# Selective scan: GpSimd makes the products h*C of two units in one instruction, and three PSUM slots rotate over 96 groups in place of 32

## Chip, core and metric

The kernel runs on one core of a Trainium2 chip. The metric is the device time of one execution in microseconds (us). The engines are TensorE (PE, with PEld for its weight loads), VectorE (DVE), ScalarE (ACT), GpSimd (POOL) and SyncE (SP), which issues most DMAs. Each runs its own queue of instructions in order and waits on semaphores.

## The reference, cut to what matters

A small hybrid network on images of 96 channels and 56 x 56 pixels, 16 of them: a gated inverted residual block, a vision Mamba block with its MLP, and two layers of Fourier mixing with a quantized MLP. The change lies in the Mamba block's selective scan over L = 3136 positions, in K = 4 directions, with 192 channels and N = 16 states:

```
u_t  = dt_t * x_t
h_n,t = exp(dt_t * A_n) * h_n,t-1 + u_t * B_n,t       (for each state n)
y_t  = sum over n of  h_n,t * C_n,t
```

B and C are one row per state, direction and image, the same for all channels. The kernel must give this for every channel, direction and image.

## The kernel before, in words

The program is a chain of phases with a barrier of all engines between them; each phase keeps its intermediates in SBUF and PSUM and passes its results through DRAM. `scan_phase` (L1270) is the one that the change touches.

**Tiling.** The 4 x 192 channel rows of an image are packed into three sets j of 2 x 128 partitions. One *turn* k of the phase is one image and one set (T = 3 x 16 = 48 turns), and has two directions d (forwards, backwards). In each direction the 3136 positions are cut into NSC = 4 chunks of SC = 784, and a chunk is scanned for each of the 16 states. One chunk and one state is a *unit*; a direction has S = 64 units, four units are a *group* (G = 16 for a direction, 32 for a turn). In a group the units have roles: FIRST, BY_POOL, SECOND, THIRD.

**Work of a unit.** PE replicates the row of B over 128 partitions by a matmul with a selection matrix, into one of three slots of `psB` (L1417). For the roles FIRST, SECOND and THIRD, DVE multiplies u into the slot (L1523) and ACT writes the decay exp(dt * A) into `da` (L1477). For BY_POOL, ACT first copies the replicated B from PSUM to `bsb` (L1465), POOL multiplies u into it (L1565), and ACT writes the decay into a slot of `psB`. DVE then scans (L1542) into `h[:, n]`. POOL multiplies h by C (L1573) in the ring `hc` of 16 units, which SP fills by DMA with rows of C replicated over the partitions, four units at a time (L1388). PE adds the product up into `psY` by a matmul with the identity (L1430). After 16 states ACT copies the sum to `y` (L1487) and stores it; in the backward direction the forward sum is first put back into `psY` (L1427).

**Order.** The order is written out by hand, for each engine as a function `group`:
- DVE: times_b of FIRST and SECOND, scan of FIRST, scan of BY_POOL, times_b of THIRD, scan of SECOND, scan of THIRD.
- ACT: copy of B for BY_POOL, copy of `psY` at a chunk's end, decays of FIRST, BY_POOL, SECOND, THIRD.
- POOL: times_b, then the products of the units 4g-2 and 4g-1 (SECOND and THIRD of the group before), then of 4g and 4g+1 (FIRST and BY_POOL of this one), each once its scan is done.
- PE: replication for BY_POOL, the adding up of unit 4g-5, replications for FIRST and for SECOND, adding up of 4g-4 and 4g-3, replication for THIRD, adding up of 4g-2. Each adding up waits for POOL's product.

**Slots.** `slot(g, role)` (L1314) gives the slot of a role; `turn_of` (L1312) rotates it by one with each group, and `freed_by` (L1318) finds which scan last used the slot, on which PE or ACT waits. 32 is not divisible by 3, so that `turn_of` gives group 31 the rotation 2 in place of 1. In groups 0 to 30 the copy's slot is the one that BY_POOL held one group back; in group 31 it is the one that THIRD held.

**Loop.** `by_groups` (L1338) writes out turn 0 and puts one turn into the body of a hardware loop with 47 passes (L1354), for each engine but SP, whose loop goes by images. In the body the semaphore values are computed in registers.

Of the kernel before, what the change touches and what calls it, by code (L numbers as in the profile page):

```python
# [11 lines left out]
ALU = mybir.AluOpType  # L12
# [27 lines left out]
def after(q):  # L40

    return q + 1 + AHEAD
# [1227 lines left out]
def scan_phase(nc, B, dt_dram, u_dram, b_dram, bc_dram, a_dram, sel_dram, w, y_dram):  # L1270


    with Phase(nc, "scan") as p:
# [33 lines left out]
        y_rows = y_dram.rearrange("b j p l -> (b j) p l")  # L1307

        G = S // 4
        PG = 2 * G  # L1310
        FIRST, BY_POOL, SECOND, THIRD = range(4)
        turn_of = [g % 3 for g in range(PG - 1)] + [2]  # L1312

        def slot(g, role):  # L1314

            return (turn_of[g % PG] + {FIRST: 0, BY_POOL: 2, SECOND: 1, THIRD: 0}[role]) % 3

        def freed_by(g, at):  # L1318

            for back in range(0 if at == THIRD else 1, 4):  # L1320
                for role in (THIRD, SECOND, BY_POOL, FIRST):
                    if (back > 0 or role < at) and slot(g - back, role) == (slot(g, SECOND) if at == -1 else slot(g, at)):
                        return 4 * back - role
            raise AssertionError

        def freed(k, d, g, at):

            return after((2 * k + d) * S + 4 * g - freed_by(d * G + g, at))

        def multiplied(k, d, g, role):  # L1330

# [74 lines left out]
        @block.tensor  # L1406
        def _(pe):
            pe.sem_inc(b_ready, AHEAD)
            pe.sem_inc(hc_used, AHEAD)
            pe.wait_ge(const, 16)  # L1410

            def replicate_b(k, d, g, role, out):
                i = 4 * g + role
                c, n = i // NS, i % NS
                t0 = span(d, c)
                for lo, hi in parts:
                    mm = pe.matmul(psB[:, out, lo:hi], sel[d][:, n, :], brow[d][:, t0 + lo:t0 + hi], start=True, stop=True)  # L1417
                mm.then_inc(b_ready, 1)

            def add_up(k, d, i):  # L1420
                c, n, q = i // NS, i % NS, (2 * k + d) * S + i
                t0 = span(d, c)
                if n == 0:
                    pe.wait_ge(y_copied, room((2 * k + d) * NSC + c, 1))
                    if d == 1:
                        for lo, hi in parts:
                            pe.matmul(psY[:, lo:hi], ident[:], y[:, t0 + lo:t0 + hi], start=True, stop=False)  # L1427
                pe.wait_ge(hc_ready, after(q))
                for lo, hi in parts:
                    mm = pe.matmul(psY[:, lo:hi], ident[:], hc[:, i % CR, lo:hi], start=n == 0 and d == 0, stop=n == NS - 1)  # L1430
                mm.then_inc(hc_used, 1)

            def group(k, d, g, earlier):
                if g == 0:
                    pe.wait_ge(loaded[d], landed(k, LOADS))
                pe.wait_ge(h_ready, freed(k, d, g, -1))
                replicate_b(k, d, g, BY_POOL, slot(d * G + g, SECOND))
                earlier(add_up, 5)
                pe.wait_ge(h_ready, freed(k, d, g, FIRST))
                replicate_b(k, d, g, FIRST, slot(d * G + g, FIRST))  # L1440
                pe.wait_ge(bsb_ready, after(copied(k, d, g)))
                replicate_b(k, d, g, SECOND, slot(d * G + g, SECOND))
                earlier(add_up, 4)
                earlier(add_up, 3)
                pe.wait_ge(h_ready, freed(k, d, g, THIRD))
                replicate_b(k, d, g, THIRD, slot(d * G + g, THIRD))
                earlier(add_up, 2)

            def rest(k, d):
                for i in range(S - 5, S):  # L1450
                    add_up(k, d, i)
            by_groups(pe, group, [rest])

        @block.scalar
        def _(act):
# [3 lines left out]
            for c in range(NSC):  # L1459
                act.sem_inc(stored[c], 16)  # L1460

            def copy_b(k, d, g):
                act.wait_ge(b_ready, after(4 * copied(k, d, g)))
                act.wait_ge(h_ready, room((2 * k + d) * S + 4 * g + BY_POOL, 4))
                act.activation(bsb[:], psB[:, slot(d * G + g, SECOND), 0:SC], ACT.Copy).then_inc(bsb_ready, 1)  # L1465

            def decay(k, d, g, role):
                i = 4 * g + role
                c, n = i // NS, i % NS
                t0 = span(d, c)  # L1470
                if role == BY_POOL:
                    act.wait_ge(h_ready, freed(k, d, g, BY_POOL))
                    out = psB[:, slot(d * G + g, BY_POOL), 0:SC]
# [23 lines left out]
            def group(k, d, g, earlier):  # L1497
                if g == 0:
                    act.wait_ge(loaded[d], landed(k, LOADS))
                copy_b(k, d, g)  # L1500
                earlier(keep, 5)
                decay(k, d, g, FIRST)
                decay(k, d, g, BY_POOL)
                decay(k, d, g, SECOND)
                earlier(store, 5)
                decay(k, d, g, THIRD)

            def rest(k, d):
                keep(k, d, S - 1)
# [4 lines left out]
        def _(dve):  # L1514
            dve.sem_inc(db_ready, AHEAD)
            dve.sem_inc(h_ready, AHEAD)

            def times_b(k, d, g, role):
# [3 lines left out]
                db = psB[:, slot(d * G + g, role), 0:SC]  # L1522
                dve.tensor_tensor(db, u[d][:, t0:t0 + SC], db, ALU.mult).then_inc(db_ready, 1)  # L1523

            def scan(k, d, g, role):
# [4 lines left out]
                ps = psB[:, slot(d * G + g, role), 0:SC]  # L1530
# [14 lines left out]
            def group(k, d, g, earlier):  # L1545
                if g == 0:
                    dve.wait_ge(loaded[d], landed(k, LOADS))
                times_b(k, d, g, FIRST)
                times_b(k, d, g, SECOND)
                scan(k, d, g, FIRST)  # L1550
                scan(k, d, g, BY_POOL)
                times_b(k, d, g, THIRD)
                scan(k, d, g, SECOND)
                scan(k, d, g, THIRD)
            by_groups(dve, group, [])

        @block.gpsimd
        def _(pool):
# [15 lines left out]

            def group(k, d, g, earlier):
# [1080 lines left out]
```

## Time and profile before

| | us |
|---|---|
| median of 3 runs | 27289.27 |
| lowest and highest | 27255.41, 27307.91 |
| the profiled execution | 27266.85 |
| its span | 27265.0 |
| PE, DVE busy in the span | 20807.1 (76%), 22117.0 (81%) |
| ACT, POOL busy in the span | 13770.4 (51%), 16455.0 (60%) |

The span is the time from the first to the last instruction of the profiled execution. The scan phase is the stretch from about 6,367 to 21,488 us. In the rows below a line number is one of the kernel before; "idle before" is how long the engine stood idle ahead of an instruction, and after "<-" stands what ended that time.

### The profile page before, as it was taken

To read this page: it belongs to the slowest core of one execution; us is meant where nothing else is said; L and a number is where in the kernel's file an instruction comes from. 1 tells how busy PE (TensorE), PEld (TensorE's weight loads), DVE (VectorE), ACT (ScalarE), POOL (GpSimd) and SP (SyncE) were. 2 spreads that over 40 slices of the span, in tenths; PEclk is the share of its full clock that TensorE was granted. 3 is DMA by queue.
4 is the path that set the end of the run, shared out by engine and by line. 5 is a ranking of instruction groups with operands and counts; after the bars stand their busy time and mean duration, and the time that the engine had idled before them with its cause. 6 is when DMAs were issued, how large, how long until landed. Compare 5 with 4: busy or idle time off the path is not lost. (4 is left out here: it accounts for less than half of the span.)

```text
span 27265.0 us, 288925 instructions
## 1 busy us (share of the span) xinstructions
PE 20807.1 (76%) x70907; PEld 10424.8 (38%) x70907; DVE 22117.0 (81%) x21752; ACT 13770.4 (51%) x17463; POOL 16455.0 (60%) x9444
## 2 busy tenths in 40 slices
PE   6888898776777777777777777777777368978888
PEld 2333343222333333333333333333333123575575
DVE  7777503888999999999999999999999763466676
ACT  4555514885444444444444444444444245545556
POOL 5666100006999999999999999999999420002003
PEclk9888999888999999999999999999999789987988
DMA  1000545778888888888888888888888893345435
GB/s 40 15 15 14 122 104 140 235 233 212 196 197 197 194 197 196 195 197 197 192 197 197 194 198 197 193 197 197 194 198 197 222 241 85 98 94 84 112 79 89
DMA packets 2000470, 4328.84 MB, mean 159 GB/s; under 512 B 654263, under 2 KB 927447, under 8 KB 1945722
## 3 DMA queue, kind: packets, MB, share of 16 engines
q1 hardware_dynamic: 1962586, 4162.02, 67.5%
q10 hardware_dynamic: 36096, 147.74, 1.7%
q8 instruction: 542, 8.88, 0.2%
q14 instruction: 1246, 10.21, 0.2%
HBM read 3507.55 MB, written 801.75 MB: 158 GB/s over the span
## 5 line engine op out<-in xcount | busy, mean ns | idle before, releaser
L1573 POOL TENSOR_TENSOR scan_c_then_hc<-scan_h,scan_c_then_hc 128x784 f32<-128x784 f32 x6144 | 11221.3, 1849 | 701.9 <-DVE scan_h L1542 697.1
L1430 PE MATMUL scan_psY<-scan_c_then_hc,scan_ident 128*128 128x512 f32 (+1 forms) x24576 | 8988.2, 498 | 0.7 <-POOL scan_c_then_hc L1573 0.7
L1477 ACT ACTIVATE scan_da<-scan_dt,scan_at 128x784 f32<-128x784 f32 x4608 | 4345.4, 943 | 3959.2 <-DVE scan_h L1542 3959.2
L1542 DVE TENSOR_TENSOR_SCAN scan_h<-scan_da,scan_h,scan_psB 128x784 f32<-128x784 f32 x3456 | 6215.9, 1823 | 0.0
L1417 PE MATMUL scan_psB<-scan_brow,scan_sel 96*128 96x512 bf16 (+1 forms) x12288 | 2906.4, 339 | 3964.9 <-DVE scan_h L1542 3613.5
L1430 PEld LDWEIGHTS scan_psY<-scan_c_then_hc,scan_ident 128*128 128x128 f32 x24576 | 4394.7, 192 | 3695.8 <-issue 3050.6
L1565 POOL TENSOR_TENSOR scan_b_then_db<-scan_u,scan_b_then_db 128x784 f32<-128x784 f32 x1536 | 2847.6, 1854 | 4005.7 <-ACT scan_b_then_db L1465 4005.7
L1523 DVE TENSOR_TENSOR scan_psB<-scan_u,scan_psB 128x784 f32<-128x784 f32 x4608 | 4263.0, 953 | 477.6 <-PE scan_psB L1417 477.5
L1417 PEld LDWEIGHTS scan_psB<-scan_brow,scan_sel 96*128 96x128 bf16 x12288 | 850.9, 99 | 6004.7 <-DVE scan_h L1542 5366.3
L1465 ACT ACTIVATE scan_b_then_db<-scan_psB 128x784 f32<-128x784 f32 x1536 | 1266.1, 824 | 2747.1 <-PE scan_psB L1417 2747.1
L2428 POOL TENSOR_TENSOR output_tiny<-output_bq 128x1 f32<-128x1 f32 x224 | 95.0, 424 | 4209.2 <-DVE output_h L2480 4209.2
L1542 DVE TENSOR_TENSOR_SCAN scan_h<-scan_psB,scan_h,scan_b_then_db 128x784 f32<-128x784 f32 x1152 | 2090.1, 1814 | 0.0
L1542 DVE TENSOR_TENSOR_SCAN scan_h<-scan_da,scan_psB 128x784 f32<-128x784 f32 x1152 | 2004.7, 1766 | 0.0
L1477 ACT ACTIVATE scan_psB<-scan_dt,scan_at 128x784 f32<-128x784 f32 x1536 | 1409.5, 918 | 1106.6 <-DVE scan_h L1542 1106.6
L701 DVE SCALAR_TENSOR_TENSOR l_psD<-l_grid,l_wdw,l_psD 128x896 f32<-128x896 f32 (+1 forms) x1280 | 1328.3, 1038 | 420.7 <-PE l_psD L465 386.5
L581 POOL TENSOR_TENSOR l_tap_sum<-l_tap_sum,l_taps 128x896 f32<-128x896 f32 (+1 forms) x640 | 1220.5, 1907 | 29.2 <-ACT l_taps L522 1.2
L465 PE MATMUL l_psD<-l_grid,l_diag 128*128 128x448 f32 x2240 | 1100.8, 639 | 154.0 <-ACT l_h L531 136.8
L570 POOL TENSOR_TENSOR l_grid<-l_up,l_dil 128x448 f32<-128x448 f32 (+1 forms) x560 | 620.5, 1108 | 987.0 <-ACT l_up L507 773.5
L1111 PE MATMUL dt_psT<-dt_raw,dt_wdt 128*128 128x448 f32 x1344 | 753.4, 710 | 470.9 <-ACT dt_raw L1131 470.4
L931 PE MATMUL conv_ps<-conv_x,conv_band 112*112 112x424 f32 (+3 forms) x2688 | 982.8, 528 | 31.7 <-DMA conv_band<-dw_pad 31.7
L465 PEld LDWEIGHTS l_psD<-l_grid,l_diag 128*128 128x128 f32 x2240 | 481.4, 225 | 775.5 <-issue 521.2
L522 ACT ACTIVATE l_taps<-l_grid,l_wdw 128x896 f32<-128x896 f32 (+1 forms) x640 | 590.2, 944 | 364.6 <-POOL l_tap_sum L581 364.1
(251 smaller groups left out, 27037.5 us busy)
## 6 DMA issues: line engine op xcount, KB each, us to landing
scan_c_then_hc<-bc_rows SPq DMA_DIRECT2D x3072, 784.0 KB, 9.0
scan_dt<-dt SPq DMA_DIRECT2D x384, 392.0 KB
scan_u<-u SPq DMA_DIRECT2D x384, 392.0 KB
dt<-dt_dt SPq DMA_DIRECT2D x96, 896.0 KB, 4.2
u<-dt_u SPq DMA_DIRECT2D x96, 896.0 KB, 5.9
spectrum_y<-first_step SPq DMA_DIRECT2D x64, 1218.0 KB
y<-scan_y ACTq DMA_DIRECT2D x192, 392.0 KB, 8.3
scan_brow<-b_rows SPq DMA_DIRECT2D x384, 147.0 KB
```

Of the source, the lines that this page charges most:

```text
L465: mm = pe.matmul(psD[:, cc % 4, :, 0:W], diag[:, t, k], grid[:, (t + s * NT) % 2, r0:r0 + 8, k % 3:k % 3 + W], start=k == 0, stop=k == TAP ...
L581: pool.tensor_tensor(acc, acc, taps[:, n - 1, 0:8 * nc_], ALU.add).then_inc(tap_added, 1)
L701: v.scalar_tensor_tensor(a, grid[:, (t + s * NT) % 2, r0:r0 + 8 * nc_, k % 3:k % 3 + W], wdw[:, t, k:k + 1], a, ALU.mult, ALU.add).then_in ...
L931: mm = pe.matmul(out[:, :, lo:lo + n_], band[s][:, k], x[s][:, bs, lo + d:lo + d + n_], start=j == 0, stop=j == KSZ - 1)
L1417: mm = pe.matmul(psB[:, out, lo:hi], sel[d][:, n, :], brow[d][:, t0 + lo:t0 + hi], start=True, stop=True)
L1430: mm = pe.matmul(psY[:, lo:hi], ident[:], hc[:, i % CR, lo:hi], start=n == 0 and d == 0, stop=n == NS - 1)
L1465: act.activation(bsb[:], psB[:, slot(d * G + g, SECOND), 0:SC], ACT.Copy).then_inc(bsb_ready, 1)
L1477: act.activation(out, dt[d][:, t0:t0 + SC], ACT.Exp, bias=0.0, scale=at[d][:, n:n + 1]).then_inc(da_ready, 1)
L1523: dve.tensor_tensor(db, u[d][:, t0:t0 + SC], db, ALU.mult).then_inc(db_ready, 1)
L1542: dve.tensor_tensor_scan(h[:, n, way], decay[:, way], db[:, way], 0.0 if c == 0 else h[:, n, last:last + 1], ALU.mult, ALU.add).then_inc(h ...
L1565: pool.tensor_tensor(bsb[:], u[d][:, t0:t0 + SC], bsb[:], ALU.mult).then_inc(dbsb_ready, 1)
L1573: pool.tensor_tensor(c, h[:, n], c, ALU.mult).then_inc(hc_ready, 1)
```

## The change

In `two_times_c` POOL multiplies two neighbouring units, i and i+1, in one instruction over 2 x 784 columns, once the scan of the second is done, and signals both to PE at its end. The order of POOL's group is: times_b, the pair 4g-2 and 4g-1, the pair 4g and 4g+1. The rotation of the slots goes by w = 0..95, the number of the group within three turns, and `slot(w, role)` needs no exception. `by_groups` writes out turns 0 to 2, and the loop's body holds three turns, with 15 passes. The other engines have the same instructions in the same order as before, apart from slots and the values that they wait for.

```diff
         G = S // 4
-        PG = 2 * G
+        PG = 6 * G
         FIRST, BY_POOL, SECOND, THIRD = range(4)
-        turn_of = [g % 3 for g in range(PG - 1)] + [2]
-
-        def slot(g, role):
-
-            return (turn_of[g % PG] + {FIRST: 0, BY_POOL: 2, SECOND: 1, THIRD: 0}[role]) % 3
+        assert PG % 3 == 0
+
+        def slot(w, role):
+
+            return (w + {FIRST: 0, BY_POOL: 2, SECOND: 1, THIRD: 0}[role]) % 3
...
-        def freed(k, d, g, at):
-
-            return after((2 * k + d) * S + 4 * g - freed_by(d * G + g, at))
+        def freed(k, d, g, w, at):
+
+            return after((2 * k + d) * S + 4 * g - freed_by(w, at))
...
-            def turn(k):
+            def turn(k, j):
                 for d in range(2):
                     for g in range(G):
...
-                            elif not isinstance(k, int):
+                            elif not isinstance(k, int) or k > 0:
                                 step(k - 1, 1, S + i)
-                        group(k, d, g, earlier)
-            turn(0)
-            with eng.Fori(1, T) as k:
-                turn(k)
+                        group(k, d, g, (2 * j + d) * G + g, earlier)
+            for j in range(3):
+                turn(j, j)
+            with eng.Fori(1, B) as b:
+                for j in range(3):
+                    turn(3 * b + j, j)
...
-            def times_c(k, d, i):
+            def two_times_c(k, d, i):
                 n, q = i % NS, (2 * k + d) * S + i
                 if i % CG == 0:
                     pool.wait_ge(c_loaded[i // CG % RINGS], 32 * ((2 * k + d) * (S // CR) + i // CR + 1))
-                pool.wait_ge(h_ready, after(q))
-                c = hc[:, i % CR]
-                pool.tensor_tensor(c, h[:, n], c, ALU.mult).then_inc(hc_ready, 1)
-
-            def group(k, d, g, earlier):
+                pool.wait_ge(h_ready, after(q + 1))
+                c = hc[:, i % CR:i % CR + 2]
+                pool.tensor_tensor(c, h[:, n:n + 2], c, ALU.mult).then_inc(hc_ready, 2)
+
+            def group(k, d, g, w, earlier):
                 if g == 0:
                     pool.wait_ge(loaded[d], landed(k, LOADS))
                 times_b(k, d, g)
-                for back in (2, 1, 0, -1):
-                    earlier(times_c, back)
+                for back in (2, 0):
+                    earlier(two_times_c, back)
 
             def rest(k, d):
-                for i in range(S - 2, S):
-                    times_c(k, d, i)
+                two_times_c(k, d, S - 2)
             by_groups(pool, group, [rest])
```

In PE's, ACT's and DVE's functions, each `slot(d * G + g, ...)` becomes `slot(w, ...)` and each `freed(k, d, g, ...)` becomes `freed(k, d, g, w, ...)`.

## Rows read from the trace of the kernel before

**Rows 1.** The page's busy tenths of DVE in 40 slices of the span.
```profile
DVE  7777503888999999999999999999999763466676
```
**Rows 2.** Busy time by engine (instructions), PE clock, DMA share, GB/s: the scan.
```profile
6367.00:21480.00 15113.00, 11221.21 (x37619) 5374.64 (x37618) 14660.81 (x10752) 7184.20 (x8063) 13933.99 (x7678) 0.98 0.88 196
```
**Rows 3.** Waits in the scan: who for whom, us in total, times, longest.
```profile
DVE scan_psB L1523 <- PE scan_psB L1417: 477.5, 95, 26.1
```
**Rows 4.** Groups of DVE by shape in the scan: busy us, mean ns, idle before.
```profile
L1542 DVE TENSOR_TENSOR_SCAN scan_h<-scan_da,scan_h,scan_psB 128x784 f32<-128x784 f32 x3456 | 6215.9, 1823 | 0.0
...
L1542 DVE TENSOR_TENSOR_SCAN scan_h<-scan_da,scan_psB 128x784 f32<-128x784 f32 x1152 | 2004.7, 1766 | 0.0
```
**Rows 5.** Timeline of DVE, rows with idle before: start us, us, [idle <-releaser].
```profile
6367.74 2.06 DVE L1523 TENSOR_TENSOR scan_psB<-scan_u,scan_psB 128x784 f32<-128x784 f32 x2 [26.14 <-PE scan_psB L1417]
...
6667.45 1.86 DVE L1523 TENSOR_TENSOR scan_psB<-scan_u,scan_psB 128x784 f32<-128x784 f32 x2 [3.75 <-PE scan_psB L1417]
...
6977.01 1.86 DVE L1523 TENSOR_TENSOR scan_psB<-scan_u,scan_psB 128x784 f32<-128x784 f32 x2 [4.19 <-PE scan_psB L1417]
...
6992.37 1.86 DVE L1523 TENSOR_TENSOR scan_psB<-scan_u,scan_psB 128x784 f32<-128x784 f32 x2 [5.65 <-PE scan_psB L1417]
...
21172.53 1.86 DVE L1523 TENSOR_TENSOR scan_psB<-scan_u,scan_psB 128x784 f32<-128x784 f32 x2 [5.70 <-PE scan_psB L1417]
...
21471.97 1.86 DVE L1523 TENSOR_TENSOR scan_psB<-scan_u,scan_psB 128x784 f32<-128x784 f32 x2 [3.68 <-PE scan_psB L1417]
```
**Rows 6.** Timeline of all engines, a steady group of the scan.
```profile
15006.52 3.66 POOL L1573 TENSOR_TENSOR scan_c_then_hc<-scan_h,scan_c_then_hc 128x784 f32<-128x784 f32 x2 [0.53 <-DVE scan_h L1542]
...
15010.12 1.87 POOL L1565 TENSOR_TENSOR scan_b_then_db<-scan_u,scan_b_then_db 128x784 f32<-128x784 f32 x1
...
15015.97 1.82 DVE L1542 TENSOR_TENSOR_SCAN scan_h<-scan_psB,scan_h,scan_b_then_db 128x784 f32<-128x784 f32 x1
...
15016.12 3.65 POOL L1573 TENSOR_TENSOR scan_c_then_hc<-scan_h,scan_c_then_hc 128x784 f32<-128x784 f32 x2 [0.53 <-DVE scan_h L1542]
...
15016.44 1.48 PE L1430 MATMUL scan_psY<-scan_c_then_hc,scan_ident 128*128 128x512 f32 x4
...
15017.84 0.50 PE L1417 MATMUL scan_psB<-scan_brow,scan_sel 96*128 96x512 bf16 x2
...
15020.46 0.84 PE L1417 MATMUL scan_psB<-scan_brow,scan_sel 96*128 96x512 bf16 x4 [0.80 <-DVE scan_h L1542]
...
15022.07 1.82 DVE L1523 TENSOR_TENSOR scan_psB<-scan_u,scan_psB 128x784 f32<-128x784 f32 x2
```
**Rows 7.** Timeline of PE at group 31 of the first turn.
```profile
6663.76 0.51 PE L1417 MATMUL scan_psB<-scan_brow,scan_sel 96*128 96x512 bf16 x2 [4.27 <-DVE scan_h L1542]
```
**Rows 8.** The loop's branches (ns min/median/max, starts); timeline of PE's loads after one.
```profile
L1354 PEldq COMPARE_BRANCH  x47: 83/7301/8097, 6980.9 to 21475.9; - x47
...
L1354 DVEq COMPARE_BRANCH  x47: 55/63/74, 6983.4 to 21478.3; - x47
...
6988.48 0.13 PEld L1417 LDWEIGHTS scan_psB<-scan_brow,scan_sel 96*128 96x128 bf16 x2 [6.42 <-issue]
```
**Rows 9.** Groups of POOL by shape in the whole trace.
```profile
L1573 POOL TENSOR_TENSOR scan_c_then_hc<-scan_h,scan_c_then_hc 128x784 f32<-128x784 f32 x6144 | 11221.3, 1849 | 701.9 <-DVE scan_h L1542 697.1 <-DMA scan_c_then_hc<-bc_rows 3.5
...
L581 POOL TENSOR_TENSOR l_tap_sum<-l_tap_sum,l_taps 128x896 f32<-128x896 f32 x480 | 1039.5, 2166 | 21.5 <-ACT l_tap_sum L522 0.5 <-ACT l_taps L522 0.4
...
L581 POOL TENSOR_TENSOR l_tap_sum<-l_tap_sum,l_taps 128x448 f32<-128x448 f32 x160 | 181.1, 1132 | 7.7 <-ACT l_taps L522 0.8
...
L2428 POOL TENSOR_TENSOR output_tiny<-output_bq 128x1 f32<-128x1 f32 x224 | 95.0, 424 | 4209.2 <-DVE output_h L2480 4209.2
```
**Rows 10.** DVE's multiplications: ns min/median/max, first and last start.
```profile
L1523 DVE TENSOR_TENSOR scan_psB<-scan_u,scan_psB x4608: 944/951/980, 6367.7 to 21477.2; 128x784 f32<-128x784 f32 x192
```
**Rows 11.** DMA issues of the page, KB each, us to landing, and a stretch by engine.
```profile
scan_c_then_hc<-bc_rows SPq DMA_DIRECT2D x3072, 784.0 KB, 9.0
...
7000.00:7280.00 280.00, 212.09 (x724) 101.88 (x724) 280.00 (x207) 138.49 (x156) 266.60 (x148) 1.00 0.92 205
```

More of the change, by code:

```diff
@@ L1309, in scan_phase, with freed_by @@
         G = S // 4
-        PG = 2 * G
+        PG = 6 * G
         FIRST, BY_POOL, SECOND, THIRD = range(4)
-        turn_of = [g % 3 for g in range(PG - 1)] + [2]
-        def slot(g, role):
-            return (turn_of[g % PG] + {FIRST: 0, BY_POOL: 2, SECOND: 1, THIRD: 0}[role]) % 3
-        def freed_by(g, at):
+        assert PG % 3 == 0
+        def slot(w, role):
+            return (w + {FIRST: 0, BY_POOL: 2, SECOND: 1, THIRD: 0}[role]) % 3
+        def freed_by(w, at):
             for back in range(0 if at == THIRD else 1, 4):
                 for role in (THIRD, SECOND, BY_POOL, FIRST):
-                    if (back > 0 or role < at) and slot(g - back, role) == (slot(g, SECOND) if at == -1 else slot(g, at)):
+                    if (back > 0 or role < at) and slot(w - back, role) == (slot(w, SECOND) if at == -1 else slot(w, at)):
                         return 4 * back - role
             raise AssertionError
-        def freed(k, d, g, at):
-            return after((2 * k + d) * S + 4 * g - freed_by(d * G + g, at))
+        def freed(k, d, g, w, at):
+            return after((2 * k + d) * S + 4 * g - freed_by(w, at))
         def multiplied(k, d, g, role):
@@ L1431, in add_up @@
                 mm.then_inc(hc_used, 1)
-            def group(k, d, g, earlier):
+            def group(k, d, g, w, earlier):
                 if g == 0:
                     pe.wait_ge(loaded[d], landed(k, LOADS))
-                pe.wait_ge(h_ready, freed(k, d, g, -1))
-                replicate_b(k, d, g, BY_POOL, slot(d * G + g, SECOND))
+                pe.wait_ge(h_ready, freed(k, d, g, w, -1))
+                replicate_b(k, d, g, BY_POOL, slot(w, SECOND))
                 earlier(add_up, 5)
-                pe.wait_ge(h_ready, freed(k, d, g, FIRST))
-                replicate_b(k, d, g, FIRST, slot(d * G + g, FIRST))
+                pe.wait_ge(h_ready, freed(k, d, g, w, FIRST))
+                replicate_b(k, d, g, FIRST, slot(w, FIRST))
                 pe.wait_ge(bsb_ready, after(copied(k, d, g)))
-                replicate_b(k, d, g, SECOND, slot(d * G + g, SECOND))
+                replicate_b(k, d, g, SECOND, slot(w, SECOND))
                 earlier(add_up, 4)
                 earlier(add_up, 3)
-                pe.wait_ge(h_ready, freed(k, d, g, THIRD))
-                replicate_b(k, d, g, THIRD, slot(d * G + g, THIRD))
+                pe.wait_ge(h_ready, freed(k, d, g, w, THIRD))
+                replicate_b(k, d, g, THIRD, slot(w, THIRD))
                 earlier(add_up, 2)
@@ L1460, in _, with copy_b, decay @@
                 act.sem_inc(stored[c], 16)
-            def copy_b(k, d, g):
+            def copy_b(k, d, g, w):
                 act.wait_ge(b_ready, after(4 * copied(k, d, g)))
                 act.wait_ge(h_ready, room((2 * k + d) * S + 4 * g + BY_POOL, 4))
-                act.activation(bsb[:], psB[:, slot(d * G + g, SECOND), 0:SC], ACT.Copy).then_inc(bsb_ready, 1)
-            def decay(k, d, g, role):
+                act.activation(bsb[:], psB[:, slot(w, SECOND), 0:SC], ACT.Copy).then_inc(bsb_ready, 1)
+            def decay(k, d, g, w, role):
                 i = 4 * g + role
@@ L1471, in decay @@
                 if role == BY_POOL:
-                    act.wait_ge(h_ready, freed(k, d, g, BY_POOL))
-                    out = psB[:, slot(d * G + g, BY_POOL), 0:SC]
+                    act.wait_ge(h_ready, freed(k, d, g, w, BY_POOL))
+                    out = psB[:, slot(w, BY_POOL), 0:SC]
                 else:
@@ L1495, in store, with group @@
                 act.dma_start(y_rows[k, :, t0:t0 + SC], y[:, t0:t0 + SC]).then_inc(stored[NSC - 1 - c], 16)
-            def group(k, d, g, earlier):
+            def group(k, d, g, w, earlier):
                 if g == 0:
                     act.wait_ge(loaded[d], landed(k, LOADS))
-                copy_b(k, d, g)
+                copy_b(k, d, g, w)
                 earlier(keep, 5)
-                decay(k, d, g, FIRST)
-                decay(k, d, g, BY_POOL)
-                decay(k, d, g, SECOND)
+                decay(k, d, g, w, FIRST)
+                decay(k, d, g, w, BY_POOL)
+                decay(k, d, g, w, SECOND)
                 earlier(store, 5)
-                decay(k, d, g, THIRD)
+                decay(k, d, g, w, THIRD)
             def rest(k, d):
@@ L1516, in _, with times_b @@
             dve.sem_inc(h_ready, AHEAD)
-            def times_b(k, d, g, role):
+            def times_b(k, d, g, w, role):
                 i = 4 * g + role
@@ L1521, in times_b, with scan @@
                 dve.wait_ge(b_ready, after(4 * copied(k, d, g) + {FIRST: 1, SECOND: 2, THIRD: 3}[role]))
-                db = psB[:, slot(d * G + g, role), 0:SC]
+                db = psB[:, slot(w, role), 0:SC]
                 dve.tensor_tensor(db, u[d][:, t0:t0 + SC], db, ALU.mult).then_inc(db_ready, 1)
-            def scan(k, d, g, role):
+            def scan(k, d, g, w, role):
                 i = 4 * g + role
@@ L1529, in scan @@
                 dve.wait_ge(hc_ready, room(q, NS))
-                ps = psB[:, slot(d * G + g, role), 0:SC]
+                ps = psB[:, slot(w, role), 0:SC]
                 if role == BY_POOL:
@@ L1543, in scan, with group @@
                                        0.0 if c == 0 else h[:, n, last:last + 1], ALU.mult, ALU.add).then_inc(h_ready, 1)
-            def group(k, d, g, earlier):
+            def group(k, d, g, w, earlier):
                 if g == 0:
                     dve.wait_ge(loaded[d], landed(k, LOADS))
[L1548 to L1554, printed above, removed]
+                times_b(k, d, g, w, FIRST)
+                times_b(k, d, g, w, SECOND)
+                scan(k, d, g, w, FIRST)
+                scan(k, d, g, w, BY_POOL)
+                times_b(k, d, g, w, THIRD)
+                scan(k, d, g, w, SECOND)
+                scan(k, d, g, w, THIRD)
             by_groups(dve, group, [])
@@ L1570, in times_c, with group @@
                     pool.wait_ge(c_loaded[i // CG % RINGS], 32 * ((2 * k + d) * (S // CR) + i // CR + 1))
-                pool.wait_ge(h_ready, after(q))
-                c = hc[:, i % CR]
-                pool.tensor_tensor(c, h[:, n], c, ALU.mult).then_inc(hc_ready, 1)
-            def group(k, d, g, earlier):
+                pool.wait_ge(h_ready, after(q + 1))
+                c = hc[:, i % CR:i % CR + 2]
+                pool.tensor_tensor(c, h[:, n:n + 2], c, ALU.mult).then_inc(hc_ready, 2)
+            def group(k, d, g, w, earlier):
                 if g == 0:
```

## The prediction

> **What bounds the kernel now.** I read the page's slices first. The scan is the long flat stretch of the trace, over half of the span, in which VectorE (DVE) stands at nine tenths or more in every slice [rows 1]. The sums over that stretch say how close each is: of 15,113 us DVE is busy 14,661, POOL 13,934, TensorE (PE) 11,221, ScalarE (ACT) 7,184, and the DMA engines 0.88 of the time [rows 2]. The list of waits says what interrupts DVE: only PE does, 95 times, 477.5 us together [rows 3]. POOL, nearly as full, waits 0.53 us for DVE in each group [rows 6]: it follows and does not lead.
>
> Then the groups by shape give DVE's own floor [rows 4]. A group of four units is three multiplications and four scans. The steady timeline repeats every 9.60 us (POOL's products of one group start at 15006.52, of the next at 15016.12), and where the scans start from an immediate zero, and take 1766 instead of 1823 ns, it is four times 0.057 less, about 9.36 us [rows 4, 6]. One turn has 8 groups of the second kind and 24 of the first: 8 x 9.36 + 24 x 9.60 = 305.3 us; times 48 turns, 14,654 us. With the 451.3 us of waiting that lie in the window (477.5 less the start's 26.1) that is 15,106, against its 15,113. So outside its 95 waits DVE never pauses, and a change in the scan is worth what it does to these 95 waits, unless it makes another engine late.
>
> Following DVE alone through the scan shows where they are [rows 5]. One is the start (26.14 us, inputs landing). All others come at the same two places. The first is at the start of group 31 of every turn, 48 times: first 3.75 us at 6667.45, last 3.68 at 21471.97, together 183.9 us. The second is one group later, at group 0 of every turn that is reached by jumping back to the head of the loop, 46 times: first 5.65 us at 6992.37, last 5.70 at 21172.53, together 267.4 us. It is missing after the first turn, which is written out ahead of the loop: one wait at 6667.45, none before 6977.01.
>
> **The break in the rotation.** At group 31 the slot for the copy is the one that unit THIRD of group 30 holds, not BY_POOL's. PE's replication of B starts only after the last scan of the group (6663.76, after 4.27 us of waiting on the scan), and copy, decay and DVE (6667.45) follow it [rows 7]. With 96 groups and 96 divisible by 3, the slot for the copy is always that of BY_POOL one group back, as in the groups 1 to 30 of today, where DVE waits for nothing. All 48 waits go: 183.9 us. Nothing else is queued behind them; what is late next is DVE itself.
>
> **The loop.** Three turns are written out ahead and three make the body: 15 passes and 14 jumps instead of 46. The jump is seen in the queues: PE's branch takes 7301 ns in the median of its 47 (83 ns the one time it falls through), DVE's own 63 ns [rows 8]. PE's next matmul after the jump starts at 6988.48 after 6.42 us in which it waited for nothing that the trace shows [rows 8]. 32 jumps go at 267.4 / 46 = 5.81 us each: 186.0 us. The 14 that stay get a little dearer: PE's last wait in the body, ahead of the branch, is for a product of POOL, and the pair makes this one later (below: it signals 1.4 us after the scan of FIRST, and the branch comes at 6980.9, 0.3 us after that scan: 1.3 us later with the way of the signal). I charge all of it: 14 x 1.3 = 18.2 us. Bounds: 0 if what DVE waits for is not tied to PE's own branch, 18 if it is.
>
> For the 14 that stay the size of the body could matter, since it triples. The row: PE stands 7.3 us at the branch with a body of one turn, some 1,570 loads and matmuls (3 x 512 + 2 x 16) and 170 register operations. The Trainium skill, page "Runtime: NRT & Kernel Launch", section "Instruction fetch mechanics", says that a taken branch out of the buffered pages forces a fetch, and that PE's buffer takes 2048 instructions. By that, today's body would still fit, so the 7.3 us would be something else, and the fetch of the tripled body would come on top: with another 7.3 us each, 102 us more. By the row, a stall that already has the length of a refetch is there at one turn's size, and nothing comes on top. I go by the row.
>
> **The pair on POOL.** 6,144 instructions of 784 columns become 3,072 of 1,568. Their length is not in the trace. One takes 1849 ns, and two in a row 3.65 or 3.66 us from start to end [rows 6, 9]. The line through 448 and 896 columns (1132 and 2166 ns) rises 2.31 ns a column [rows 9]; 1.849 + 784 x 0.00231 = 3.66 us. The one-column product takes 424 ns [rows 9]; if all of that were fixed, the pair would be 2 x 1.849 - 0.424 = 3.27 us. Upwards, the 896-column product has 2.42 ns a column, so 3.79 us. I take 3.66, next to what two singles take.
>
> POOL's work in a group is then 3.66 + 1.85 + 3.66 = 9.17 us, and it has one wait in the cycle, some 0.1 us, for the scan of unit BY_POOL: 9.27 against DVE's 9.36 and 9.60. POOL still follows. What moves is the place of its work. Today the products of FIRST and BY_POOL start when the scan of FIRST ends (0.53 us of waiting, then 15006.52); now they wait for the scan of BY_POOL, 1.75 us later. The multiplication by u of the next group starts at 15010.12 today and would at 15011.9; the scan that needs it starts at 15015.97 [rows 6], so the slack of 4.0 us after its 1.85 become 2.2. The pair SECOND and THIRD then ends 5.5 us after that (15017.4, or 1.4 us after the scan of FIRST), and PE's addition of SECOND, which starts at 15016.44 today, must wait 1.0 us for it. Behind that addition in PE's queue stand the replication for the next copy (today 15017.84, then 15018.9), by it the copy on ACT, one more addition, and the replications of FIRST and SECOND: today 15020.46, released by the scan of SECOND, then 15020.6. DVE wants them at 15022.07 and 0.9 us later, and they take 0.84 us together [rows 6]. About 0.9 us are left, 0.6 in a group of 9.36 us. At a chunk's end ACT's copy of y and, for the second direction, two more matmul pairs come in; there the same sum leaves 0.5 us. In the steady groups the pair costs and gives nothing: 0 us. It can cost only if it is over 3.7 us, and really only over (9.60 - 1.95) / 2 = 3.83 us, since the reserve of 0.5 to 0.9 us bridges four groups of 9.36.
>
> A longer POOL instruction could hold something that DVE needs. The row: DVE's multiplications lie at 944 to 980 ns over all 4,608 [rows 10], beside a POOL that is busy 92% of the stretch, so none has ever been held. 0 us.
>
> DMA: the ring of C has 16 units, a load lands 9.0 us after its issue, and it is wanted almost three groups, 26 us, after its slots are free; they come free 1.0 us later. 0 us. At the full rate, without the waits, the queues carry some 2% more than today's 0.88 of the stretch. A stretch without waits, in the third turn, is at 0.92 with DVE busy all 280 us [rows 2, 11].
>
> At the very end a pair starts after the last scan instead of one single: 1.8 us more on the path.
>
> **Sum.** 183.9 + 186.0 - 18.2 - 1.8 = 349.9 us. From the profiled execution, 27,266.9 us (span 27,265.0 and 1.9 around it), that is 26,917. That execution is 22 us under the median of the runs, 27,289.3, from which it would be 26,939. I forecast 26,930.
>
> **Rivals.**
> A, slower: POOL becomes the bound of the scan, because the pair is long. The place is the cycle of POOL's three instructions, the price (2P + 1.95 - 9.60) us in 1,152 groups and (2P + 1.95 - 9.36) in 384. At P = 3.83 it costs 384 x 0.25 = 96 us less what the reserve bridges; it eats the whole gain where the mean of the excess is 0.23 us, P = 3.91; at P = 4.0, over by 0.35 and 0.59, it costs 630 us and the kernel takes 27,560. For it: POOL has just 0.1 to 0.4 us of air in a group. Against it: 2.42 ns a column is the dearest row of this length, 4.0 would be 2.55. 4%.
> B, the jumps get dearer with the body, and the 14 cost twice their 7.3 us at PE: + 102 us, 27,030. For it: I have no row of a larger body. Against it: the 7.3 us are already there. 7%.
> C, the break is not what makes the 3.8 us; or the wait comes back at PE in other groups because its reserve of 0.5 to 0.9 us is less than I reckon, say 0.12 us in each of 1,536 groups: 27,115. For it: five steps of my reckoning stand behind one another. Against it: groups 1 to 30 have the very slot order that all will have. 8%.
> D, the change only moves time, and nothing is measured: POOL at P = 3.9 pays back nearly all, 27,260. 3%.
>
> **How the numbers follow.** The forecast has 78%, with its own range 26,890 to 26,980 (the terms' bounds of 0 to 18 us at the jumps, and 25 us either way from one set of runs to another). To leave out no more than two in ten, the range takes in B: 26,870 to 27,050. About 0.2%, 55 us, is what a measurement of this kernel can tell from no change. Faster by more: forecast, B and C, 93%; within: D, 3%; slower: A, 4%.
>
> **What would show it.** Right: DVE's waits for PE in the scan fall from 95 to 15, the start and 14 of 6 to 7.5 us, together some 125 us; no wait at group 31; the scan's stretch shorter by about 350 us; POOL's products 3,072 of 3.6 to 3.7 us; the wait of POOL for the scan once in each group; PE waiting for POOL's product, as it hardly does today, without DVE waiting for PE. Wrong: pairs over 3.83 us and DVE waiting in most groups; branches of PE over 10 us; waits of DVE at group 31 still there.

## The result and the profile after

| | before | after |
|---|---|---|
| median of 3 runs, us | 27289.27 | 27073.9 |
| lowest to highest | 27255.41 to 27307.91 | 27036.36 to 27087.72 |
| profiled execution | 27266.85 | 27073.9 |
| first to last DVE instruction of the scan | 15,113.9 | 14,898.2 |

The ratio is 0.992 with an interval of 0.9898 to 0.9943: 215 us faster where 359 were forecast, and 24 us above the upper end of the forecast range. The scan itself became 215.8 us shorter, so the whole gain lies there; the rest of the profiled execution differs by some 20 us, as it does from run to run.

The page of the kernel after, its slices of PE, of the granted clock and of DVE:

```profile
PE   5888898776888888888888888888888368978888
...
DVE  7777502888999999999999999999999762566676
...
PEclk8888999888999999999999999999999689978988
```

Over the scan (columns as in [rows 2]), then the waits (as in [rows 3]) and POOL's group (as in [rows 9]). The first row and the waits take the same window as before, from 6,367 us on:

```profile
6367.00:21480.00 15113.00, 12123.54 (x37628) 5678.55 (x37628) 14788.67 (x10776) 7136.76 (x8064) 13507.42 (x4608) 0.95 0.89 199
...
POOL scan_c_then_hc L1575 <- DVE scan_h L1544: 1304.5, 1536, 2.4
PE scan_psY L1432 <- POOL scan_c_then_hc L1575: 1005.8, 2342, 1.4
...
DVE scan_psB L1525 <- PE scan_psB L1419: 233.2, 348, 25.7
...
L1575 POOL TENSOR_TENSOR scan_c_then_hc<-scan_h,scan_c_then_hc 128x1568 f32<-128x1568 f32 x3072 | 10775.1, 3508 | 1308.2 <-DVE scan_h L1544 1304.5 <-DMA scan_c_then_hc<-bc_rows 3.6
```

Three things are to be seen. The pair takes 3508 ns, a little less than the 3.66 us of the forecast. DVE's waits for PE halved in sum, from 477.5 to 233.2 us, but they are 348 and not 15. And PE, which hardly ever waited for POOL, does so 2,342 times; it does the same matmuls as before and is busy for 12,124 us in place of 11,221 [rows 2], at a mean clock of 0.95 of full in place of 0.98. More busy time for the same work is PE at the lower of its two clock levels, 1.2 GHz in place of 2.4, for part of the time.

The timeline of the kernel after shows one stretch of low clock (start us, us, engine, [idle before]):

```profile
15002.42 0.50 PE L1419 MATMUL scan_psB<-scan_brow,scan_sel 96*128 96x512 bf16 x2 [1.31 <-DVE scan_h L1544]
...
15003.51 2.48 PE L1432 MATMUL scan_psY<-scan_c_then_hc,scan_ident 128*128 128x512 f32 x4 [0.58 <-POOL scan_c_then_hc L1575]
...
15005.78 0.86 PE L1419 MATMUL scan_psB<-scan_brow,scan_sel 96*128 96x512 bf16 x2
...
15006.43 2.00 PE L1432 MATMUL scan_psY<-scan_c_then_hc,scan_ident 128*128 128x512 f32 x4
...
15008.26 0.83 PE L1419 MATMUL scan_psB<-scan_brow,scan_sel 96*128 96x512 bf16 x4
...
15008.80 1.86 DVE L1525 TENSOR_TENSOR scan_psB<-scan_u,scan_psB 128x784 f32<-128x784 f32 x2 [0.34 <-PE scan_psB L1419]
```

PE stands 1.31 us until THIRD's slot is free, works 0.50, stands 0.58 for POOL's pair, and then one addition takes 2.48 us where it takes 1.48 [rows 6], a replication 0.86 for 0.50, the next addition 2.00. The chain ends at DVE, which stands 0.34 us for a slot. The granted clock of the stretches says what happened (us, PE, PEld, DVE, ACT, POOL busy, clock, DMA share, GB/s):

```profile
14998.00:15003.50 5.50, 3.42 (x11) 1.55 (x10) 5.50 (x5) 2.84 (x4) 5.45 (x3) 1.00 0.78 182
15003.50:15007.50 4.00, 3.99 (x8) 2.03 (x9) 4.00 (x4) 0.74 (x2) 3.26 (x1) 0.57 0.77 155
15007.50:15009.50 2.00, 2.00 (x9) 1.09 (x9) 1.66 (x2) 1.92 (x4) 2.00 (x2) 1.00 0.00 0
```

Over the whole scan it is the same. Apart from the start and the 14 jumps of the loop, DVE waits 334 times, 138.7 us together (0.08 us more is lost each time, as DVE else starts that much before its predecessor's recorded end: 165 us in all). Ahead of 333 of these waits a stretch of lower clock lies within 8 us; the other one, of 0.1 us, is at the scan's start. There are 349 such stretches in the scan (335 and those at the 14 jumps), against 94 before, which were those at the breaks and jumps. Group 31 no longer stands out, and the 14 jumps cost 69.0 us, 4.9 each. DVE's spacing is what it was: a group repeats in 9.60 us, or 9.36, wherever there is no wait.

That is a coincidence counted, not yet a cause. A theory says: PE waits for the pair's late signal, its clock falls, and PE at half speed uses up the reserve. Its rivals: PE's queue has become too late at any clock; POOL's later place; one long instruction; the longer body. The experiments take these apart.

### The profile page after: what moved, and what is told of

It is laid out like the page before. It is cut to its first block and busy times, and to the rows that moved or that the text cites. A ratio compares the mean times of both kernels' runs of the same rounds, so it can differ in the third digit from the quotient of the medians.

```text
span 27072.0 us, 284014 instructions
## 1 busy us (share of the span) xinstructions
PE 21689.8 (80%) x70907; PEld 10723.7 (40%) x70907; DVE 22144.8 (82%) x21752; ACT 13716.9 (51%) x17463; POOL 16023.8 (59%) x6372
## 5 line engine op out<-in xcount | busy, mean ns | idle before, releaser
L1575 POOL TENSOR_TENSOR scan_c_then_hc<-scan_h,scan_c_then_hc 128x1568 f32<-128x1568 f32 x3072 | 10775.1, 3508 | 1308.2 <-DVE scan_h L1544 1304.5
L1432 PE MATMUL scan_psY<-scan_c_then_hc,scan_ident 128*128 128x512 f32 (+1 forms) x24576 | 9598.4, 525 | 1038.5 <-POOL scan_c_then_hc L1575 1005.8
L1432 PEld LDWEIGHTS scan_psY<-scan_c_then_hc,scan_ident 128*128 128x128 f32 x24576 | 4517.9, 198 | 5603.9 <-issue 3267.7
L1525 DVE TENSOR_TENSOR scan_psB<-scan_u,scan_psB 128x784 f32<-128x784 f32 x4608 | 4313.0, 968 | 233.3 <-PE scan_psB L1419 233.2
L1419 PEld LDWEIGHTS scan_psB<-scan_brow,scan_sel 96*128 96x128 bf16 x12288 | 1030.9, 101 | 3513.1 <-DVE scan_h L1544 2779.6
```

The lines of the kernel that those rows point to most:

```text
L1575: pool.tensor_tensor(c, h[:, n:n + 2], c, ALU.mult).then_inc(hc_ready, 2)
```

## The experiments

In the table, scan is the time from DVE's first to its last instruction in the profiled execution; small waits are those of DVE under 2 us (count, sum); jump is DVE's mean wait at one.

| kernel | ratio to before | median us | scan | small waits | jump |
|---|---|---|---|---|---|
| after | 0.992 | 27,074 | 14,898 | 334, 139 | 4.9 |
| e1 rotation and loop, no pair | 0.9844 [0.983, 0.9859] | 26,864 | 14,709 | 1, 0.1 | 3.9 |
| e2 pair alone | 1.0044 [1.0031, 1.0058] | 27,418 | 15,254 | 323, 137 | |
| e3 additions one later | 0.9877 [0.9862, 0.9892] | 26,961 | 14,796 | 1, 0.1 | 10.1 |
| e4 THIRD three times | 0.9851 [0.9836, 0.9865] | 26,909 | 14,721 | 3, 1.3 | 4.6 |
| e5 late joint singles | one run | 27,116 | 15,007 | 376, 235 | 5.6 |
| e6 late singles | one run | 26,919 | 14,709 | 1, 0.1 | 3.9 |
| e7 e1, load behind jump | 0.9823 [0.9809, 0.9836] | 26,828 | 14,674 | none but at jumps | 1.4 |
| e8 before, load behind jump | 0.9915 [0.9901, 0.9928] | 27,074 | 14,906 | | 1.3 |
| e9 loop alone | 0.9932 [0.9911, 0.9953] | 27,094 | 14,935 | 1, 0.1 | 6.0 |
| e10 e3, load behind jump | 0.9858 [0.9838, 0.9877] | 26,881 | 14,723 | 2, 0.2 | 4.9 |

One of the small waits in each count is the 0.1 us at the scan's start. The medians come from three sets of runs, in which the kernel before had 27,296 (e1 to e4), 27,308 (e5 to e8) and 27,279 (e9, e10). Between sets the ratios and the scan's stretch are the better measure; kernels are compared by them below.

**e1, the change without its pair.** `times_c` has its old form again, and the edit to the order in the kernel after is:

```diff
-                for back in (2, 0):
-                    earlier(two_times_c, back)
+                for back in (2, 1, 0, -1):
+                    earlier(times_c, back)
```

> The change without its pair: POOL makes the products one unit at a time, as before, with the new rotation over 96 groups and the body of three turns. Theory 1 (the pair's late signal lets PE stand idle, its granted clock falls to the lower level, and PE is then late for DVE): without the pair no low clock outside the loop's jumps, no small waits of DVE; 27,289 - 184 (breaks) - 32 x 5.8 (jumps) = about 26,920, less if the jumps that stay cost 4.9 us as after the change (26,905). Theory 2 (PE's additions are late enough by themselves, whatever the clock): the same, 26,905 to 26,920. Theory 3 (the longer body or the new slots cause the small waits): they stay, 27,070.

26,864 us, and a scan 189 us shorter than with the pair. The small waits are gone, and the low stretches are 14, those at the jumps. The body of three turns and the new slots are not the cause. This kernel alone has what was forecast for the whole change, and more: 404 us in the scan. The waits in the scan, and the same stretch of 14,600 us in this kernel and in the one after:

```profile
DVE scan_psB L1525 <- PE scan_psB L1419: 81.3, 15, 26.4
...
6400.00:21000.00 14600.00, 10983.41 (x37348) 5260.09 (x37348) 14545.15 (x10672) 7147.79 (x8004) 13830.83 (x7624) 1.00 0.91 201
```

```profile
6400.00:21000.00 14600.00, 11877.47 (x36875) 5564.05 (x36876) 14395.01 (x10537) 6993.19 (x7901) 13235.27 (x4517) 0.96 0.89 199
```

DVE gets 135 instructions more through in the same time, and POOL is busier, since it has lost the 0.15 us that the pair saves: POOL's own time is not what held DVE.

**e2, the pair alone**, on the kernel before, with the same `two_times_c`:

> The kernel before with the pair alone, old rotation, body of one turn. Theories 1 and 2: the 48 + 46 long waits of before stay (451 us) and some 330 small waits of 0.3 to 0.7 us come on top, 160 to 180 us with the shifts around them: 27,289 + 170 = about 27,460. Theory 3: no small waits, 27,290.

27,418, slower than before by 0.44% (0.31 to 0.58): the pair is a loss by itself, 140 us in the scan. 323 small waits, 322 of them behind a low stretch, as in the kernel after. They cost as much as there, 137 us and 0.08 us each; the total is under what I expected since the 48 waits at group 31 came to 144 us in place of 184, which was not looked into.

```profile
DVE scan_psB L1523 <- PE scan_psB L1417: 580.4, 411, 25.7
```

**e3, PE's additions one unit later.**

```diff
-                earlier(add_up, 5)
+                earlier(add_up, 6)
...
-                earlier(add_up, 4)
-                earlier(add_up, 3)
+                earlier(add_up, 5)
+                earlier(add_up, 4)
...
-                earlier(add_up, 2)
+                earlier(add_up, 3)
...
-                for i in range(S - 5, S):
+                for i in range(S - 6, S):
...
+                decay(k, d, g, w, FIRST)
                 earlier(keep, 5)
-                decay(k, d, g, w, FIRST)
```

> The changed kernel with PE's four additions of a group each one unit later (units 4g-6, 4g-5, 4g-4, 4g-3 in place of 4g-5 to 4g-2), and ACT's copy of y behind the decay of FIRST. The product that PE waited for after the replication for THIRD is then long done. Theories 1 and 2: hardly a wait of PE for POOL, low clock only at the 14 jumps, the small waits of DVE gone: 27,074 - 165 = about 26,905. If the small waits came from POOL's multiplication by u being later, or from the body: 27,070.

```profile
DVE scan_psB L1525 <- PE scan_psB L1419: 168.5, 15, 26.8
```

PE waits for POOL once or twice in the whole scan, the small waits are gone, 14 low stretches are left; POOL's place is unchanged from the kernel after, so that is not the cause either. But 26,961 is 56 over what was expected, and the excess has its place: the 14 jumps cost 10.1 us each. That became a question of its own (e7, e10).

**e4, more work for PE.** The replication for THIRD is done three times, the first two without a signal:

```diff
                 pe.wait_ge(h_ready, freed(k, d, g, w, THIRD))
+                for _ in range(2):
+                    for lo, hi in parts:
+                        c, n = divmod(4 * g + THIRD, NS)
+                        pe.matmul(psB[:, slot(w, THIRD), lo:hi], sel[d][:, n, :], brow[d][:, span(d, c) + lo:span(d, c) + hi], start=True, stop=True)
                 replicate_b(k, d, g, THIRD, slot(w, THIRD))
```

> The changed kernel in which PE replicates B for THIRD three times in the same place (same values), so that it works in the time in which it would stand idle for POOL's product; this is more work for PE, 0.7 us in a group, and DVE gets THIRD 0.6 us later, with over 1 us of slack. Theory 1: busier, PE keeps its clock: under 60 low stretches in place of 349, the small waits of DVE gone or nearly, about 26,920. Theory 2: the clock is not the cause and PE has less reserve than after the change: the small waits stay or grow, 27,070 to 27,200.

This run tells the clock from mere lateness. PE has 3,072 replications more, in front of the addition that is late, and nothing else is changed, and its scan is 177 us shorter than that of the kernel after. The timeline of e4 at the same place, DVE's waits, then the 14,600 us:

```profile
15002.16 0.84 PE L1451 MATMUL scan_psB<-scan_brow,scan_sel 96*128 96x512 bf16 x4 [1.24 <-DVE scan_h L1548]
15002.83 0.49 PE L1419 MATMUL scan_psB<-scan_brow,scan_sel 96*128 96x512 bf16 x2
15003.26 1.58 PE L1432 MATMUL scan_psY<-scan_c_then_hc,scan_ident 128*128 128x512 f32 x4
...
DVE scan_psB L1529 <- PE scan_psB L1419: 92.5, 17, 26.5
...
6400.00:21000.00 14600.00, 12498.33 (x43422) 5976.79 (x43421) 14535.26 (x10665) 7120.92 (x7999) 13396.82 (x4571) 1.00 0.90 201
```

PE stands 1.24 us for THIRD's slot, as in the kernel after (1.31), then works through to the end of the pair. The addition takes 1.58 us and not 2.48, the clock is 1.00, and DVE has 3 small waits. The addition starts 1.24 us after the scan of BY_POOL does (15002.02), where in the kernel after it is 1.25 (15002.26): PE is as late, and at full clock that costs DVE nothing.

**e5 and e6, the pair's timing without the long instruction.** Both keep two instructions of 784 columns and start the first as late as the pair; e5 signals both at the end of the second, e6 each at its own end:

```diff
-                pool.wait_ge(h_ready, after(q))
+                pool.wait_ge(h_ready, after(q + 1 - i % 2))
                 c = hc[:, i % CR]
-                pool.tensor_tensor(c, h[:, n], c, ALU.mult).then_inc(hc_ready, 1)
+                product = pool.tensor_tensor(c, h[:, n], c, ALU.mult)
+                if i % 2:
+                    product.then_inc(hc_ready, 2)
```

(e6 has the first line alone.)

> The changed kernel's rotation and body, with two instructions for a pair, but with the pair's timing: both wait for the second scan, and PE is told of both at the end of the second. Theory 1 (PE waits for the joint late signal between two stretches of idleness, and its clock falls): as after the change, 300 or more small waits of DVE, each behind a stretch of low clock, 27,070 to 27,100. If one long instruction as such did it (a port held longer): no small waits, 26,865.

> As the kernel with late joint singles, but each product signals for itself; the start is as late as the pair's. The product that PE needs after the replication for THIRD is then signalled 1.85 us earlier than the pair's. Theory 1: no wait of PE for it, low clock only at the 14 jumps, no small waits, 26,865. If POOL's later place in the group (its multiplication by u 1.8 us later) did it: small waits as after the change, 27,070.

```profile
DVE scan_psB L1525 <- PE scan_psB L1419: 339.1, 390, 25.9
...
DVE scan_psB L1525 <- PE scan_psB L1419: 80.6, 15, 25.7
```

The first row is e5's, the second e6's. e5 has 376 small waits, 375 behind a low stretch, and 235 us of them, more than the kernel after; its second product ends some 0.15 us later than the pair would, which fits but was not varied by itself. Both kernels were run once. e6 has none, and a scan of 14,709.4 us against 14,709.5 of e1. (Its one time, 26,919, is higher than e1's by what lies outside the scan.) So neither the late start nor the length of an instruction matters. What matters is that the signal for unit 4g-2 comes 1.85 us later, since it comes with that for 4g-1.

**e7 and e8, what a jump waits for.** In the traces PE goes on 11.0 to 11.2 us after the issue of the last load of C ahead of a jump: before, issued 3.6 us ahead of the end of FIRST's scan in group 31 and PE on at 7.6 behind it; after, 4.4 and 6.8; e1, 5.1 and 5.9; e3, 2.2 and 9.0. (A load is issued in two halves, 0.7 us apart. These are the times of the second; the first is the one 2.9 us ahead in what was expected of e10.) The edit moves that load behind the jump (e7 on e1; in e8 on the kernel before, without `j == 0`):

```diff
-                sp.wait_ge(hc_used, room(q + CG - 1, CR))
+                if d == 0 and g == 1 and j == 0:
+                    sp.wait_ge(b_ready, after(4 * copied(b * 3 + j, 0, 0)))
+                else:
+                    sp.wait_ge(hc_used, room(q + CG - 1, CR))
```

> The change without its pair (26,864), and SP issues one load of C, that for group 1 of every third turn, only when PE has done the first replication after the jump, in place of some 5 us ahead of the jump. In four kernels PE goes on 11.0 to 11.2 us after the issue of the last load ahead of the jump. Theory F (the fetch of the instructions stands behind this load in the DMA queues): with no load in flight PE goes on within 3 us of its branch, DVE waits under 1.5 us in place of 3.9, 26,864 - 14 x 2.5 to 3.9 = 26,810 to 26,830. Rival (the fetch takes its 5.7 us whatever is in flight): 26,864.

> The kernel before with that load behind the jump in every turn, nothing else. Theory F: DVE's wait at the 46 jumps falls from 5.8 us to 0 to 1.5, the 48 breaks of 3.8 us stay: 27,290 - 46 x 4.3 to 5.8 = 27,025 to 27,090. Rival: 27,290.

In both PE goes on 4.0 us after the end of FIRST's scan, 3.7 to 3.9 after its branch. At the same jump, in e1 and then in e7:

```profile
8191.60 0.13 PEld L1419 LDWEIGHTS scan_psB<-scan_brow,scan_sel 96*128 96x128 bf16 x2 [4.54 <-issue]
...
8195.74 1.86 DVE L1525 TENSOR_TENSOR scan_psB<-scan_u,scan_psB 128x784 f32<-128x784 f32 x2 [4.03 <-PE scan_psB L1419]
```

```profile
8192.62 0.11 PEld L1422 LDWEIGHTS scan_psB<-scan_brow,scan_sel 96*128 96x128 bf16 x2 [2.75 <-issue]
...
8194.82 1.86 DVE L1528 TENSOR_TENSOR scan_psB<-scan_u,scan_psB 128x784 f32<-128x784 f32 x2 [0.30 <-PE scan_psB L1422]
```

e8 is faster than the kernel before by 0.85% with one wait changed, and its 46 jumps cost 58 us in place of 267. What is left, the fetch if theory F holds, takes time of its own, 3.7 to 3.9 us against the "within 3" that I expected, but most of that lies beside DVE's last two scans. e7 is the fastest kernel of this study; against e1 its scan is 35 us shorter, and the intervals of the two ratios overlap.

**e9, the loop alone.** Singles, a body of three turns, and the old slots:

```diff
-        PG = 6 * G
+        PG = 2 * G
...
-        assert PG % 3 == 0
+        turn_of = [g % 3 for g in range(PG - 1)] + [2]
...
-            return (w + {FIRST: 0, BY_POOL: 2, SECOND: 1, THIRD: 0}[role]) % 3
+            return (turn_of[w % PG] + {FIRST: 0, BY_POOL: 2, SECOND: 1, THIRD: 0}[role]) % 3
```

> The change without its pair and without its rotation: the body has three turns, and the slots break at every 32nd group as before. 48 breaks of 3.8 us stay against the kernel with rotation and loop (26,864): + 184, and the 14 jumps cost 5.8 us in place of 3.9, since after a break the load of C stands later before the jump: + 27. About 27,075, and 95 - 32 = 63 waits of DVE for PE. If the break were not the cause of the 3.8 us: 26,870.

```profile
DVE scan_psB L1525 <- PE scan_psB L1419: 300.9, 63, 25.7
```

63 waits, 300.9 us; a scan of 14,935, 225 us over e1. The 48 breaks are back, and with them the dearer jumps, 6.0 in place of 3.9 us.

**e10, e3 with the load behind the jump**, the edit of e7 on e3:

> The changed kernel with its pair, PE's additions one unit later and the load of C behind the jump. The kernel with the additions later lost 10.1 us at each of 14 jumps, and its last load of C was issued 2.9 us ahead of the end of FIRST's scan. If that load was all of it, the jumps fall to 1 to 2 us: 26,961 - 14 x 8.5 = about 26,840, the same as without the pair (26,828). If the later additions themselves make the jump dear: 26,960.

The jump fell from 10.1 to 4.9 us, not to 1 or 2. PE goes on at 4.1 us, as in e7, and then this:

```profile
8195.32 0.61 PE L1422 MATMUL scan_psB<-scan_brow,scan_sel 96*128 96x512 bf16 x1 [2.46 <-issue]
8198.62 0.38 PE L1422 MATMUL scan_psB<-scan_brow,scan_sel 96*128 96x272 bf16 x1 [2.69 <-issue]
```

After one matmul PE stands a second time, 2.7 us, for nothing that the trace shows. It does so at all 14 jumps of e10 (2.2 to 2.8 us) and of e3 (2.3 to 2.8), and at none of e1 and e7. A second fetch would fit; no run varied it, so its cause is open. So the load explains half of e3's dear jumps, and this second pause most of the rest.

## Why the forecast was wrong, step by step

The ledger in the scan, in us of its stretch: 15,114 before, less 404 for rotation and loop (e1), plus 189 for the pair (after against e1), gives 14,898. The forecast had 370 for the first, less 18 at the jumps, and 2 for the pair. So two terms missed with opposite signs: the pair cost 187 us more than the sum had, and rotation and loop gave 52 more. The second hid part of the first; in e1 the first term stands alone, and its time, 26,864, lies just under the whole forecast range.

- **DVE as the floor, 9.60 and 9.36 us a group, and all loss in 95 waits**: right (the two terms add up to 15,105, not 15,106, on which nothing hangs). In every kernel of the study the groups without a wait keep these two periods.
- **The break, 183.9 us in 48 waits**: right in place and cause (e9 against e1). It was worth somewhat more, 225 us, of which 14 x 2.1 = 29 at the jumps: where the group ahead of a jump isn't delayed, the load of C stands further ahead of it. The breaks themselves were 191 us in e9, and 0.08 us of overlap at each makes 4 more.
- **The jumps, 32 x 5.8**: right in number. The 14 that stay became cheaper, 4.9 after and 3.9 without the pair, where I charged 7.1. The term "1.3 us more, as PE's branch comes later" is mis-sized and its mechanism is false: PE's branch did come 0.9 us later than before, but all engines go on together, 11 us after the last load of C was issued.
- **The pair's length, 3.66 us**: 3.51. Under the price at which POOL would bind; rivals A and D did not come. POOL waits once in each of 1,536 groups, as forecast.
- **"In the steady groups the pair costs and gives nothing: 0 us"**: this step failed, and with it "without DVE waiting for PE". It cost 189 us in the scan, of which 165 in 334 small waits, 14 at the jumps, and some 10 in waits too short to list and at the end. The queue behind the addition was reckoned rightly: PE waited 0.6 us where I said 1.0, and e4 shows that the reserve of 0.9 us holds. It was reckoned with PE's durations at full clock. The rows had PE at 1.00 [rows 11], with pauses of 0.80 and 1.77 us in a group and over 3 us of work between them; I did not ask what a second pause, half a microsecond behind the first, would do to the clock. Rival C had the place ("the wait comes back at PE", 0.12 us a group, against 0.11 measured), but argued from the reserve and gave it 8%.
- **The length of the body (rival B)**: did not come. PE's branch is 5.5 us in the median with three turns, shorter than 7.3 with one. The Trainium skill, page "Runtime: NRT & Kernel Launch", section "Instruction fetch mechanics", says that a taken branch out of the buffered pages forces a fetch by DMA. e7 and e8 agree with that, and in them most of the stall beyond 3.7 to 3.9 us went when the load of C was no longer ahead. With that load moved, PE's branch takes 3.6 us with a body of one turn (e8) and 3.8 with three (e7): so the size of the body adds next to nothing. That one turn's body would still fit, which the prediction worked out from the page's 2048 instructions, is not what these runs show: it stalls as well.

## What to carry to other kernels

Merging two instructions also merges their signals, and whoever needs the first product then waits for the last product: look at who waits for the first one before counting the overhead saved. Where TensorE has little reserve, a pause added in front of it can be paid for twice, once as a wait and once more as work at half the clock, so judge a new wait on it with the durations of both levels. And a loop's jump can cost more when a large load has just been issued: here moving one load of C behind the jump took away 209 of the 267 us that the 46 jumps cost (e8). Writing fewer jumps is the other way.

## What the runs showed of the hardware that was not expected

- PE is idle for less time in total in a group after the change (0.19 + 1.31 + 0.58 us in the group shown, and 0.80 + 1.77 before), and yet its clock falls 335 times outside the jumps, where before it never fell outside jumps and breaks. What changed is that two pauses now lie only 0.5 us of work apart, where over 3 us of work lay between them. Filling the second pause with matmuls (e4) kept the clock at 1.00. A steady group before, then one after:

```profile
15006.50 0.50 PE L1417 MATMUL scan_psB<-scan_brow,scan_sel 96*128 96x512 bf16 x2 [1.77 <-DVE scan_h L1542]
...
15010.86 0.84 PE L1417 MATMUL scan_psB<-scan_brow,scan_sel 96*128 96x512 bf16 x4 [0.80 <-DVE scan_h L1542]
...
15011.53 2.80 PE L1430 MATMUL scan_psY<-scan_c_then_hc,scan_ident 128*128 128x512 f32 x8
```

```profile
14983.22 0.50 PE L1419 MATMUL scan_psB<-scan_brow,scan_sel 96*128 96x512 bf16 x2 [1.30 <-DVE scan_h L1544]
...
14984.32 1.58 PE L1432 MATMUL scan_psY<-scan_c_then_hc,scan_ident 128*128 128x512 f32 x4 [0.59 <-POOL scan_c_then_hc L1575]
```

- Two such pauses do not always do it. In the group just shown they are as long as in the one at 15002.42, the addition takes 1.58 us and the clock stays at 1.00. Of some 1,040 groups of the kernel after with pauses of about this size (1.0 us or more, then 0.4 or more), the clock fell in 335, and in no other group outside the jumps. What decides between them is open.
- The stall at a jump ended 11.0 to 11.2 us after the issue of the last 1.6 MB load of C in four kernels; in these the four compute engines went on within 0.2 to 0.6 us of each other in the median (1.2 at most); with that load moved behind the jump (e7, e8) ACT goes on 2.5 us after its own branch, PE 3.7 to 3.9.
- In e2 POOL's body of one turn is some 270 instructions long, and POOL goes on 0.2 us after its branch, while with some 330 in the kernel before it stood 5.7 us like the rest. PE stalled in both. With three turns, some 800 or 990 instructions, POOL stalled too (in the median 5.0 us after, 3.9 in e1, 2.7 in e7). Why it did not with 270 is open.
- DVE's recorded durations rose in every other run (its multiplications from 953 to between 955 and 968 ns in the mean, its scans likewise), while the spacing of its instructions stayed at 9.60 us a group in the groups without a wait. A sum of busy time grew by up to 1.6% with no work added; the spacing of starts is what told the rate.
